# Expert attention units: where the scores of strips 0 and 1 stand among the transposed scores of a quarter

## The edit

In each quarter the turned scores of both halves of the keys (t = 0 and 1) are issued in one run, with the strips in the order 0, 1, 2, 3. The scores of strips 0 and 1 for the maxima follow together. Before, strip 0's scores stood between the two halves and the strips came in the order 1, 2, 3, 0. Operations, data and waits are the same; only their places in TensorE's program differ.

```diff
             def turned_scores(k, t):
-                for r in (1, 2, 3, 0):
+                for r in range(4):
                     mm = pe.matmul(bank[r][:, t * S:(t + 1) * S], km[u % 2][strip(r), ORDER[k], t * P:(t + 1) * P], qs[u % 2][strip(r), k // 2, :],
                                    start=t == 0, stop=t == NT - 1)
                 if t == NT - 1:
                     mm.then_inc(done["ex_scoredT"], 1)
...
                     turned_scores(k, 0)
+                    turned_scores(k, 1)
                 if nx:
                     score(k, 0)
-                if own:
-                    turned_scores(k, 1)
-                if nx:
                     score(k, 1)
```

## What the kernel has to compute

```python
def expert_step(acc, params):
    qw, qb_, kw, kb_, vw, vb_, ow, ob_, g = params
    q = (x @ qw.T + qb_).reshape(B, S, H, Dh).transpose(0, 2, 1, 3)
    k = (x @ kw.T + kb_).reshape(B, S, H, Dh).transpose(0, 2, 1, 3)
    v = (x @ vw.T + vb_).reshape(B, S, H, Dh).transpose(0, 2, 1, 3)
    scores = jnp.einsum('bhqd,bhkd->bhqk', q, k) * scale
    p = jax.nn.softmax(scores, axis=-1)
    o = jnp.einsum('bhqk,bhkd->bhqd', p, v)
    o = o.transpose(0, 2, 1, 3).reshape(B, S, E) @ ow.T + ob_
    return (acc + o * g[..., None], None)
```

## The kernel as it stood

| | before |
|---|---|
| median of three runs | 2692.34 us |
| profiled execution: its time, its span | 2689.62 us, 2687.8 us |
| TensorE busy | 2338.2 us, 87% of the span |
| VectorE busy | 1691.0 us, 63% |
| ScalarE busy | 1137.3 us, 42% |
| turned scores of the units (L418), 4096 matmuls | 350.9 us |
| scores for the maxima (L412), 2048 matmuls | 323.6 us |
| maxima (L717), 1024 reductions | 668.7 us, VectorE idle before them 166.3 us |
| exponentials (L690) | 615.4 us, ScalarE idle before them 551.8 us |

### Profiler output for the unedited kernel

How to read it: one execution, slowest core, us unless ns; L and a number is a source line. 1 busy time by engine, 2 the same in 40 slices (tenths; PEclk the granted TensorE clock), 3 DMA queues, 4 the chain that set the end, 5 groups by cost and what they waited for, 6 DMA issues and landing times.

```text
span 2687.8 us, 58756 instructions
## 1 busy us (share of the span) xinstructions
PE 2338.2 (87%) x24102; PEld 1574.5 (59%) x24102; DVE 1691.0 (63%) x3980; ACT 1137.3 (42%) x1655; POOL 913.5 (34%) x1092
## 2 busy tenths in 40 slices
PE   4756799997899589999999999999976884998999
PEld 4733577776455355655555555555544663665776
DVE  3787355552778568888888878888655555763111
ACT  3024233331233236666666656666533340343343
POOL 0236123332677344444444444444221003320000
PEclk8579899996899779999999999999978886998999
DMA  3025123221110000000000000000000001000000
GB/s 130 1 87 181 58 85 95 70 79 49 36 33 25 4 1 5 2 5 2 5 2 5 2 5 5 2 5 2 1 1 1 1 1 63 2 2 1 1 9 9
DMA packets 71527, 71.91 MB, mean 27 GB/s; under 512 B 51040, under 2 KB 64480, under 8 KB 68832
## 3 DMA queue, kind: packets, MB, share of 16 engines
q1 hardware_dynamic: 68944, 66.36, 7.6%
q10 hardware_dynamic: 2320, 1.79, 0.2%
HBM read 43.90 MB, written 24.25 MB: 25 GB/s over the span
## 4 chain that ended last, share of the span: by engine, by line
PE 49%; DVE 13%; issue 2%; ACT 1%; POOL 1%; DMA 1%; POOLq 0%; SPq 0%; DVEq 0%; PEldq 0%; another core or an unknown queue 0%; ACTq 0%
PE turned L418 8%; PE values L433 7%; DVE negM L717 6%; PE pair L412 5%; PE pair L1647 4%; PE turned L1629 4%; PE misc L485 3%; PE misc L514 1%; PE turned L588 1%; PE misc L466 1%; PE misc L522 1%; PE turned L1547 1%; DVE acc L763 1%; PE turned L1359 1%; DVE negM L788 1%
## 5 line engine op out<-in xcount | busy, mean ns | idle before, releaser
L690 ACT ACTIVATE PX<-turned 128x1024 f32<-128x1024 f32 (+1 forms) x640 | 615.4, 1001 | 551.8 <-PE turned L418 339.9
L717 DVE TENSOR_REDUCE negM<-pair 128x2 bf16<-128x512 f32 x1024 | 668.7, 693 | 166.3 <-PE pair L412 152.1
L418 PE MATMUL turned<-qs,qk 32*128 32x256 f32 x4096 | 350.9, 401 | 21.4 <-ACT PX L690 15.9
L412 PE MATMUL pair<-kf_bf,qk_bf 32*128 32x256 bf16 x2048 | 323.6, 273 | 13.5 <-DVE negM L717 6.0
L418 PEld LDWEIGHTS turned<-qs,qk 32*128 32x128 f32 x4096 | 247.5, 185 | 77.2 <-issue 65.0
L433 PE MATMUL values<-PX,values_of_heads 128*32 128x256 f32 x4096 | 274.9, 386 | 0.2 <-ACT PX L690 0.2
L914 POOL TENSOR_SCALAR qs<-mix,keep 128x256 f32<-128x256 f32 x160 | 149.2, 941 | 334.5 <-PE turned L418 313.9
L933 POOL TENSOR_TENSOR qk_bf<-mix,head_mask 128x1024 bf16<-128x1024 f32 x80 | 154.2, 1928 | 184.2 <-ACT mix L699 130.8
L412 PEld LDWEIGHTS pair<-kf_bf,qk_bf 32*128 32x128 bf16 x2048 | 132.3, 93 | 142.1 <-DVE negM L717 112.7
L916 POOL TENSOR_SCALAR qk<-mix,head_mask,setup_sum 128x256 f32<-128x256 f32 x320 | 173.4, 555 | 0.0
L433 PEld LDWEIGHTS values<-PX,values_of_heads 128*32 128x32 f32 x4096 | 107.0, 109 | 94.2 <-issue 43.4
(11 more groups left out here) (472 smaller groups left out, 4337.4 us busy)
## 6 DMA issues: line engine op xcount, KB each, us to landing
values_of_heads<-relay_on SPq DMA_DIRECT2D x16, 576.0 KB, 4.2
relay_mixed<-mix SPq DMA_DIRECT2D x8, 640.0 KB, 3.0
PX<-relay_mixed SPq DMA_DIRECT2D x8, 640.0 KB, 4.4
relay_on<-late SPq DMA_DIRECT2D x4, 1152.0 KB, 5.2
relay_on<-mix SPq DMA_DIRECT2D x4, 1152.0 KB, 5.2
relay_v<-V64s SPq DMA_DIRECT2D x4, 1040.0 KB, 5.6
relay_v<-late SPq DMA_DIRECT2D x4, 1040.0 KB, 5.6
V64s<-relay_v SPq DMA_DIRECT2D x4, 1040.0 KB, 7.4
```

The source lines that it names most:

```text
L412: mm = pe.matmul(PAIR[:, r % 2, t * S:(t + 1) * S], qm_bf[v % 2][strip(r), ORDER[k], t * P:(t + 1) * P], kf_bf[v % 2][strip(r), :], start= ...
L418: mm = pe.matmul(bank[r][:, t * S:(t + 1) * S], km[u % 2][strip(r), ORDER[k], t * P:(t + 1) * P], qs[u % 2][strip(r), k // 2, :], start=t ...
L690: act.activation(PX[:, slot:slot + 2, 0:cols], ST[half][:, :, 0:cols], ACT.Exp, scale=8 ** -0.5).then_inc(done["ex_exped"], 1)
L717: dve.tensor_reduce(negM[:, k // 2, :, 32 * r + SHIFT_ROW[ORDER[k]]], PAIR[:, r % 2, :].rearrange("p (t s) -> p t s", t=NT), X_AXIS, ALU.m ...
```

## Forecast, written ahead of the run

TensorE was taken to bound the expert stage (busy 289.5 of 300 us), VectorE close behind at 246.5. Terms of +0.25, +0.1 and -0.15 gave about +0.2 us a unit, +13 us over 64 units: 2704 us, range 2682 to 2728.

## Timing with the edit

Slower: a run takes 1.9% more time than it did.

The changed kernel takes 2738.03 us (median of four runs, 2727.68 to 2746.37) against 2692.36 us before. The ratio on record is 1.0192, 95% interval 1.016 to 1.0223; the two medians alone give 1.0170, inside that interval. The kernel is slower by 1.7 to 1.9%, outside the range that was given.

What follows compares the result with a forecast made beforehand.

Steps and rivals of the forecast that it cites:

- The direction: Expert stage, each quarter: ScalarE's exponentials 0.2 us earlier, VectorE's maxima 0.25 to 0.3 us later; net slower, 0.5%.
- The sum: Per unit: +0.25 us in quarter 2, +0.1 in quarters 0 and 1, -0.15 by packing and earlier exponentials, about +0.2.
- Quarter 0, the step that failed: Quarters 0 and 3 have slack on VectorE and keep 0.07 us; the total put +0.1 on quarters 0 and 1.
- Size of the delay: VectorE's maxima in each quarter: start 0.25 to 0.3 us later with the change.
- Quarter 2: The second maximum, on the chain, releases strip 3's scores, so most of 0.25 us is paid; counted as +0.25.
- Packing and the earlier exponentials: Run of scores packs up to 0.07 us a quarter tighter; ScalarE's gain counts only in quarter 2; together -0.15 a unit.
- The way to the other side: Unbroken run packs 0.2 us tighter every quarter, VectorE's idle absorbs its delay: about 2650 us; faster by over 1%: 0.10.

## Looking back

### Why the prediction was wrong, and what it had right

**The main cause.** Each of the 64 units (one expert on one batch) has four quarters, 0 to 3. In each quarter TensorE makes "turned" fp32 scores, which feed ScalarE's exponentials, and plain bf16 scores of the next unit in four strips of 32 rows, of which VectorE takes the maxima. By moving strip 0's plain scores behind all turned scores, the change starts VectorE's first maximum of each quarter 0.42 us later after TensorE's first turned matmul (1.45 us in place of 1.04 in quarter 2). The scores of strip 3 wait for the second of these maxima; the shift of the queries by the maxima runs behind it on VectorE, and the next projection waits for the shift. So TensorE partly stands still, and partly runs strip 3's scores alone that used to run beside strip 2's. The unit grows from 15.00 to 15.87 us. With TensorE's program of before, and a copy on VectorE that starts each first maximum equally late, a unit took 15.88 us and the kernel 1.0184 times the time before; the change takes 1.0192. With the change in place and the first maximum taken over half of its keys, 0.43 us long in place of 0.69, the kernel took 1.0002 times the time before. The order of the strips is not the cause: with all turned scores first but the strips in the old order the kernel took 1.0212 times the time before, and with the new order alone 1.0028.

**The direction was right, and so was the kind of cause.** It was forecast that VectorE loses more than ScalarE gains. ScalarE's exponentials do start earlier, 1.22 us after the first turned matmul in place of 1.41, as forecast. One link of the mechanism, below, was not seen.

**The sum.** The forecast was +0.2 us a unit, and +0.87 was measured. Of the 0.67 us between them 0.47 lie in quarters 0 and 1 (+0.57 in place of +0.1), 0.15 in the gain from packing and earlier exponentials that did not come, and 0.06 in quarter 3; quarter 2 came 0.01 us below its term.

**Quarter 0, the step that failed.** The forecast said that quarters 0 and 3 have slack on VectorE and keep a gain of 0.07 us, and in its sum put 0.1 us on quarters 0 and 1 together; the two do not agree, and no row was given for the slack of quarter 0. Quarter 0 paid 0.42 us, half of the loss. Two waits make it up. Strip 3's scores wait for the second maximum: they ended 3.20 us after the first turned matmul in place of 2.90, so they had 0.12 us of slack and would have cost 0.30. But behind that maximum, in VectorE's order, comes the shift (0.41 us), and the projection of the next unit waits for the shift, because both use one bank; this brings the other 0.12 to 0.13 us. The projection started 0.26 us after the shift both before and after. In the profile before no row showed that wait, since the matmuls ahead of the projection ended just then; the chain listed 0.00 us of "issue" there, and 0.13 us after the change.

**Size of the delay, the second miss.** The forecast had VectorE 0.25 to 0.3 us later. It measured 0.42 us: strip 0's plain scores themselves start 0.97 us after the first turned matmul in place of some 0.56. Each quarter has some slack and pays one for one beyond it. With a copy on VectorE that made the maxima 0.33 us late in the kernel before, quarters 0 to 3 paid 0.32, 0.07, 0.15 and 0.01 us, and the kernel took 2717.83 us, which is still inside the forecast's range of 2682 to 2728; with the delay of the change they paid 0.42, 0.15, 0.24 and 0.06. So quarter 0 has no slack at all, quarters 1 and 2 about 0.26 and 0.18, quarter 3 about 0.35 (delay less payment). For a delay near the forecast one, quarter 0 was the miss; it took the larger delay to leave the range.

**Quarter 2.** The forecast had +0.25 us on the chain of maxima; it measured +0.24 (3.49 to 3.73 us). This is in part luck: the delay was larger than forecast, and the quarter has 0.18 us of slack where the forecast saw next to none.

**Packing and the earlier exponentials.** The forecast counted −0.15 us a unit for both. The run of scores, from the first turned matmul to the values, shrank from 1.30 to 1.28 us in quarters 1 and 2, so packing gave 0.02 us a quarter in place of 0.07. No gain from the earlier exponentials was left in the change, because late maxima held quarter 1 up; with the maximum shortened, quarter 1 took 3.38 us, 0.11 less than before.

**The way to the other side.** The forecast's strongest rival was that an unbroken run packs 0.2 us tighter in every quarter. The same 1.28 us refute it.

### What to carry to other kernels

When two kinds of work share one engine's queue, find who waits for each kind, and do not put last the one whose consumer is nearly as busy and feeds back into the queue. Here the plain scores feed VectorE, whose maxima release TensorE's next steps, and a delay of 0.42 us a quarter cost 0.87 us a unit. Further forward was no better either: with strip 0's plain scores ahead of all turned ones the kernel took 1.0034 times the time before.

When judging slack, follow the other engine's whole order behind the delayed step, shared banks included, and not only the first wait that it releases. A constant gap between an end on one engine and a start on another (0.25 to 0.26 us here, before, after, with both delaying copies and with the shortened maximum) can betray a wait that is on time today and that no row lists; the program's waits confirm it.

To separate lateness from a change of order, leave the order alone and make the suspected engine late by a dummy operation, sized until the start times match.

### What the runs showed of the hardware

Matmuls in different 32-row strips start out of program order in these records. In the kernel before, the program has eight turned matmul records (two for each strip) ahead of strip 0's scores, then eight more. Its timeline:

```profile
1210.50 0.92 PE L418 MATMUL turned<-qs,qk 32*128 32x256 f32 x11
...
1211.06 0.38 PE L412 MATMUL pair<-kf_bf,qk_bf 32*128 32x256 bf16 x2
...
1211.23 0.43 PE L418 MATMUL turned<-qs,qk 32*128 32x256 f32 x4
...
1211.44 0.27 PE L412 MATMUL pair<-kf_bf,qk_bf 32*128 32x256 bf16 x1
...
1211.50 0.37 PE L418 MATMUL turned<-qs,qk 32*128 32x256 f32 x1
```

Eleven turned matmuls start ahead of the first score: three of the second half have passed it, which is what one queue for each strip would give. In the run with strip 0 first in the order and its scores still between the halves, only eight start ahead. So the scores between the halves held up strips 1, 2 and 3 little or not at all, which fits with the 0.02 us that taking them out gave; no run tests this link by itself. The Trainium skill, "TensorE: Matmul & The Clock Gate", Part 3, says that tiles in different row groups overlap, and here the trace agrees: 16 turned matmuls of 374 ns or more take 1.15 us together. The same part says that matmuls start and end strictly in program order; the eleven starts above differ from that, and for the starts the measurement decides.
